# Turned maxima of the second units in the bank of the turned sums, and both statistics of a slot in its first half

### Which function is being tuned?

```python
x = L0_attn_x
x = x + _L0_attn_ref(_layernorm(x, axis=-1), L0_attn_Wq, L0_attn_Wk, L0_attn_Wv, L0_attn_Wo)
x = x + _L0_ffn_ref(_layernorm(x, axis=-1), L0_ffn_w_router, L0_ffn_w1, L0_ffn_w2, L0_ffn_bias)
```

### What was edited?

- The four products of `maxima_T` for units 2g + 1 write columns 384 to 511 of `o_ps` instead of `tail_ps`, and `shifts` reads them there. Units 2g stay in `tail_ps`.
- Before `maxima_T(2 * g + 1)` TensorE no longer waits for the residual of tile g - 2, the copied logits (slot 6) or the read counts (slot 1).
- In slot 5 TensorE waits for the copy of the first turned normed rows already before `maxima_T(2 * g + 1)`, and for the reduced maxima before it turns the second normed rows into `o_ps`.
- VectorE takes the statistics of a finished tile (now tile g - 3) in the first half of a slot before `small`, where they were in the second half with tile g - 2; the ones of later sequences come in the first half of every slot, after `small` and before `residual`.

```diff
--- before.py
+++ after.py
@@ -150,6 +150,8 @@
         hidden_ps = [sT_ps[:, i // 2, i % 2, :] for i in range(FC)]
         slotsT_ps = u_ps[:, :]
         y_ps = [o_ps, proj_ps]
+
+        maxima_ps = [tail_ps, o_ps]
 
         ld_qkv = sem("ld_qkv")
         ld_w = sem("ld_w")
@@ -661,7 +663,7 @@
             def shifts(u):
 
                 dve.wait_ge(s_maxT, u + 1)
-                nc.vector.tensor_reduce(negmax[:, :], tail_ps[:, MAXIMA:MAXIMA + P].rearrange("p (k q) -> p q k", q=32),
+                nc.vector.tensor_reduce(negmax[:, :], maxima_ps[u % 2][:, MAXIMA:MAXIMA + P].rearrange("p (k q) -> p q k", q=32),
                                         AX.X, ALU.max, negate=True).then_inc(s_negmax, 1)
                 dve.wait_ge(s_negmax, u + 1)
                 nc.vector.tensor_copy(negmax_hi[:, :], negmax[:, :]).then_inc(d_hi, 1)
@@ -832,10 +834,11 @@
 
 
                 g = b * TILES + t
-                if half == 1 and not (first and t < 2):
-                    dve.wait_ge(s_x2, g - 1)
-                    done = tile_stats((t - 2) % TILES, g - 2)
-                    if t == 1:
+                if half == 0 and not (first and t < 3) or g == NTILE - 1:
+                    at = g - 3 + half
+                    dve.wait_ge(s_x2, at + 1)
+                    done = tile_stats(at % TILES, at)
+                    if t == 2:
                         chain.mark(done)
                 if first and t < 2:
                     if t == 1 and half == 0:
@@ -844,9 +847,12 @@
                         done = tile_stats(t * TILES + i, (1 + t) * TILES + i)
                     if t == 1 and half == 1:
                         chain.mark(done)
-                elif t < 2 and half == 0 and b + 2 < BATCH:
+
+            def stats_ahead(b, t, first):
+
+                if t < 2 and not first and b + 2 < BATCH:
                     tile_stats(TILES + 6 + t, (b + 2) * TILES + 6 + t)
-                elif t >= 2 and half == 1 and b + 3 < BATCH:
+                elif t >= 2 and b + 3 < BATCH:
                     tile_stats(TILES + t - 2, (b + 3) * TILES + t - 2)
 
             def small(b, t, half, chain, route, old_route, first=False, last=False):
@@ -910,6 +916,7 @@
                 part_max(2 * g + 1)
                 gap(b, t, 0, chain, first)
                 small(b, t, 0, chain, route, old_route, first, last)
+                stats_ahead(b, t, first)
                 if not (first and t < 2):
                     residual(g - 2)
                 if not first and t == 6:
@@ -1075,7 +1082,7 @@
 
                 pe.wait_ge(s_kmax, u + 1)
                 for i in range(4):
-                    last = mm(tail_ps[STRIP * i:STRIP * (i + 1), MAXIMA:MAXIMA + P], kmax[:, u % 2, :], ident[:, :],
+                    last = mm(maxima_ps[u % 2][STRIP * i:STRIP * (i + 1), MAXIMA:MAXIMA + P], kmax[:, u % 2, :], ident[:, :],
                               start=True, stop=True)
                 last.then_inc(s_maxT, 1)
 
@@ -1162,12 +1169,8 @@
                     pe.wait_ge(s_k_sb, n)
                     normed_T(n, (t + 4) // 2 % PAIRS)
 
-                if left:
-                    pe.wait_ge(s_x2, g - 1)
-                    if t == 6 and not first:
-                        pe.wait_ge(s_lg_sb, b)
-                    if t == 1 and b > 1:
-                        pe.wait_ge(d_route, ROUTE_STEPS * (b - 2) + COUNTS_READ)
+                if t == 5 and not first:
+                    pe.wait_ge(s_xn2T_sb, 2 * (b - 1) + 1)
                 maxima_T(2 * g + 1)
                 pe.wait_ge(s_exp, 2 * g + 1)
                 if ahead:
@@ -1175,7 +1178,7 @@
                         pe.wait_ge(s_k_sb, b * PAIRS + (t + 1) // 2 + 1)
                     fill((t + 1) % TILES, 0)
                 if t == 5 and not first:
-                    pe.wait_ge(s_xn2T_sb, 2 * (b - 1) + 1)
+                    pe.wait_ge(s_negmax, 2 * g + 2)
                     normed_again_T(b, 1)
 
                 shifted(2 * g + 1)
```

### What does the profiler show before the change?

How to read it: one execution, slowest core, us unless ns; L and a number is a source line. 1 busy time by engine, 2 the same in 40 slices (tenths; PEclk the granted TensorE clock), 3 DMA queues, 4 the chain that set the end, 5 groups by cost and what they waited for, 6 DMA issues and landing times.

```text
span 904.4 us, 19175 instructions
## 1 busy us (share of the span) xinstructions
PE 761.4 (84%) x7456; PEld 545.6 (60%) x7458; DVE 514.2 (57%) x1560; ACT 449.9 (50%) x916; POOL 354.0 (39%) x317
## 2 busy tenths in 40 slices
PE   8899999999999999999999997303999789798880
PEld 3556566566566566566565564202899679687780
DVE  3887887887887887877887876500212121211210
ACT  3656585585585586585585562001444243243320
POOL 2000000023222222223223143553478778678777
PEclk9999999999998999999999996555999999899895
DMA  2951100010100110100100111113255454555433
GB/s 67 365 220 34 33 8 13 27 34 26 48 29 23 39 38 27 50 30 26 48 29 29 45 39 32 62 41 120 19 85 80 79 105 58 79 105 60 81 33 32
DMA packets 48578, 54.21 MB, mean 60 GB/s; under 512 B 6001, under 2 KB 37384, under 8 KB 47472
## 3 DMA queue, kind: packets, MB, share of 16 engines
q0 software_dynamic: 22528, 17.22, 13.5%
q1 hardware_dynamic: 25968, 35.86, 12.0%
HBM read 17.70 MB, written 31.59 MB: 54 GB/s over the span
## 4 chain that ended last, share of the span: by engine, by line
PE 30%; DVE 30%; issue 17%; POOL 16%; DMA 5%; POOLq 1%; ACT 1%; DVEq 0%; SPq 0%; ACTq 0%
POOL out L435 14%; DVE kmax L658 6%; PE u_ps L1094 5%; DVE moving L672 5%; PE tail_ps L1078 4%; PE sT_ps L1069 3%; DVE negmax L664 3%; DMA out<-y_sb,xg 3%; PE sT_ps L1086 3%; DVE negmax_hl L669 3%; DVE ctx_sb L684 3%; POOL slots_dram L353 2%; DVE negmax_hi L667 2%; PE tail_ps L1114 2%; PE o_ps L1103 2%
## 5 line engine op out<-in xcount | busy, mean ns | idle before, releaser
L435 POOL DMA_INDIRECT out<-y_sb,xg x128 | 198.3, 1549 | 82.3 <-DVE y_sb L1003 42.8
L353 POOL DMA_INDIRECT slots_dram<-send_rows,slot_id x112 | 110.2, 984 | 172.4 <-PE sT_ps L1086 144.3
L509 ACT ACTIVATE probsT<-sT_ps 128x1024 f32<-128x1024 f32 x128 | 132.1, 1032 | 72.3 <-PE sT_ps L1086 70.3
L658 DVE TRANSPOSE_TENSOR_REDUCE kmax<-sT_ps 128x32 f32<-128x1024 f32 x128 | 159.4, 1245 | 9.9 <-PE sT_ps L1069 9.6
L590 ACT ACTIVATE hT<-sT_ps 128x512 f32<-128x512 f32 x128 | 76.6, 598 | 145.2 <-PE sT_ps L1284 137.3
L1069 PE MATMUL sT_ps<-qbd,kT 64*128 64x256 f32 x1024 | 133.3, 380 | 0.0
L368 POOL TENSOR_TENSOR xbias<-x_sb,bias_sb 128x256 f32<-128x256 f32 x32 | 23.4, 731 | 280.1 <-PE sT_ps L1086 272.5
L1284 PE MATMUL sT_ps<-xT_hl,w_hl 128*128 128x512 f32 x384 | 105.5, 427 | 20.0 <-DVE xT_hl L990 20.0
L1069 PEld LDWEIGHTS sT_ps<-qbd,kT 64*128 64x128 f32 x1024 | 98.5, 191 | 9.8
L1284 PEld LDWEIGHTS sT_ps<-xT_hl,w_hl 128*128 128x128 f32 x384 | 75.7, 204 | 37.2 <-issue 13.2
L990 DVE TENSOR_TENSOR xT_hl<-u_ps,xT_hl 128x512 fp32r<-128x512 f32 x32 | 22.1, 689 | 109.7 <-ACT xT_hl L583 109.7
(11 more groups left out here) (135 smaller groups left out, 1090.0 us busy)
## 6 DMA issues: line engine op xcount, KB each, us to landing
slots_dram<-empty_rows SPq DMA_DIRECT2D x8, 1096.0 KB, 14.8
xg<-slots_dram SPq DMA_DIRECT2D x32, 274.0 KB, 4.3
out<-xbias SPq DMA_DIRECT2D x32, 128.0 KB, 1.8
w_sb<-in_L_ffn_w SPq DMA_DIRECT2D x16, 256.0 KB, 3.2
send_rows<-rows_sb SPq DMA_DIRECT2D x7, 548.0 KB, 3.1
out<-y_sb,xg POOLq DMA_INDIRECT x128, 3.3
slots_dram<-send_rows,slot_id POOLq DMA_INDIRECT x112, 2.4
out<-empty_rows SPq DMA_DIRECT2D x1, 1024.0 KB, 19.8
```

Source lines behind the costliest of these rows:

```text
L353: pool.indirect_dma_start(out=slots_dram, out_offset=bass.IndirectOffsetOnAxis(ap=slot_id[:, k, j:j + 1].bitcast(U32), axis=0), in_=rows[: ...
L435: pool.indirect_dma_start(out=out, out_offset=bass.IndirectOffsetOnAxis(ap=xg[:, r, 4 * c + k, ROW - 1:ROW].bitcast(U32), axis=0), in_=y_s ...
L509: nc.scalar.activation(probsT[:, gp].rearrange("p b k h q -> p (b k h q)"), sT_ps[:, gp].rearrange("p b c -> p (b c)"), ACT.Exp).then_inc( ...
L658: nc.vector.tensor_reduce(kmax[:, u % 2, :], sT_ps[:, u % 2].rearrange("p b (c q) -> p (b c) q", q=32), AX.X, ALU.max, apply_transpose=Tru ...
```

### How long did it take before?

| | before |
|---|---|
| median of 3 runs | 908.19 us |
| profiled execution, its time | 906.1 us |
| its span | 904.4 us |
| TensorE (PE) busy | 761.4 us (84%) |
| VectorE (DVE) busy | 514.2 us (57%) |
| ScalarE (ACT) busy | 449.9 us (50%) |
| GpSimd (POOL) busy | 354.0 us (39%) |
| mean granted TensorE clock | 0.925 |
| 320 to 395 us: PE, DVE, ACT busy | 70.59, 62.74, 51.33 us of 75 |

### What did the forecast say?

Attention's chain of waits was taken to alternate between VectorE and TensorE. Per sequence 3 x 0.54 + 1.5 - 1.1, about 2.0 us, makes 16 in eight; less a third to TensorE, about 11 net: 897 us, range 889 to 905.

### What happened to the run time?

New time over old: 0.9825, so faster.

| | before | after |
|---|---|---|
| median | 908.44 us (4 runs) | 892.80 us (4 runs, 891.55 to 894.11) |
| ratio to before | | 0.9825 (95% interval 0.9804 to 0.9846) |
| profiled execution: time, span | 906.1, 904.4 us | 891.55, 889.8 us |
| mean granted TensorE clock | 0.925 | 0.932 |

What follows compares the result with a forecast made beforehand.

Steps and rivals of the forecast that it cites:

- the main term: First halves of slots 0, 2 and 4: without TensorE's wait for the residual, 0.54 us each falls out per sequence.
- one of the two terms: Statistics moved to first halves: second halves lose 1.5 us a sequence, first halves gain 1.1.
- The step that failed: Statistics cost first halves about 0.9 us in slots 0, 2 and 4, some 0.2 in slot 7; free where VectorE waits.
- The way to the other side: Statistics fill first halves of slots 2, 3, 4, 7, delay residual and shifts 0.4 us each; TensorE absorbs savings: 912 us.
- its third: Attention stage: TensorE, close behind at about 94% busy, takes back perhaps a third of the 16 us gained.
- New waits: Slot 5's awaited copy and reduction end earlier, and the turned sums' bank is free in time, so no added wait binds.

### Why was the prediction right, and where it was not?

The time was forecast as 897 us (889 to 905) and measured as 892.8 us. The direction and the main term held; one of the two terms was wrong. A slot below is the work on one tile of 128 rows, eight to a sequence; its first half ends with the reduction of the maxima of its second unit.

- **The main cause, shown.** TensorE turned the maxima of every second unit only after the residual of an earlier tile was added, though it doesn't read it: both lay in one bank. With that wait put back into the changed kernel, and all else as changed, the kernel took 906.66 us against 892.80; with the bank changed and the wait dropped, and the statistics left where they were, 893.49. The wait is worth 13.9 us, nearly the whole gain of 15.6 (the medians of the kernel before differed by up to 1.2 us between measurements). In the chain of waits of a slot 2 the distance from residual to reduction went from 0.54 us (turn 0.47) to zero.
- **That the wait was there for the bank.** The Trainium skill, "PSUM — Partial Sum Buffer", section "PSUM bank collisions raise a hardware error", says that TensorE writing a bank while another engine reads it in the same 32 partitions is an error even in disjoint columns, and is fine in different banks. No run here let the two overlap in one bank; what the runs show is that the kernel runs without the wait once the product is in another bank, and that the new bank without dropping the wait gives nothing (906.66 us, against 907.24 before).
- **Where it pays.** Forecast: 0.54 us each in slots 0, 2 and 4, nothing in odd slots and slot 6, so 1.6 us a sequence and 13 us in eight. Measured with the bank changed and the wait dropped, and nothing else, in the sequences with full clock: 1.35, 1.36, 1.03, 0.85 and 0.82 us, about 8.7 us for eight. In the fifth sequence the first halves of slots 0, 2 and 4 became 0.36, 0.49 and 0.37 us shorter, and not 0.54, since TensorE's own products ahead of the turn were next in line; slot 6, forecast as nothing, gave 0.16; and slot 1 took 0.35 back, for no reason that the forecast had. That the sum came out a third lower, as the forecast allowed for TensorE, is in part luck. Compared with both statistics moved (the change against the same kernel with the wait back outside slot 6) the wait is worth more, 7.4 us in five sequences (2.45, 2.14, 1.21, 0.51 and 1.13), about 12 for eight, and the runs say about as much, 905.05 against 892.80 us. That it is dearer because the statistics then stand ahead of it is likely, but not shown.
- **The step that failed: what the statistics cost in the first halves.** Forecast: second halves lose 1.5 us a sequence, first ones gain 1.1 (about 0.9 in slots 0, 2 and 4, 0.2 in slot 7, nothing elsewhere), so some 3 us gained in eight. Moved alone, the statistics measured 1.0005 of the time before (0.9981 to 1.0029). In the fifth sequence the second halves did lose 1.60 us, as forecast. But the first ones gained 2.14: 1.11 in slots 0, 2 and 4, 0.38 in slot 7, and 0.39 and 0.25 in slots 1 and 3, which were forecast as free. In slots 3 and 7 TensorE had set the pace, and the two statistics made VectorE the later one: in slot 7 the half went from 4.03 to 4.41 us, which is all that slot 6's second half had saved. The dearest was slot 2, with 0.54 us: the first norm step there comes behind the statistic just taken and waits for it (1.46 us from the start of the partial maximum to that step instead of 1.16), and the second statistic is another 0.2. In slot 1 VectorE was idle before the reduction, a thing that came with the bank and wait alone as well. The forecast also counted both statistics in all eight sequences, while those of later sequences fill slots 2 to 7 in the first five only. The way to the other side that the prediction named, first halves delayed and the saving absorbed, was right about this part: it didn't decide the whole, as the dropped wait outweighed it.
- **One of the two statistics pays.** With the wait gone, the move of the finished tile's alone gave 888.70 us, 4.8 below the bank and wait alone, and 4.1 below the change (nearer 3 if the 1.2 us are taken off by which the kernel before differed between those two measurements). I had treated the two as one term. That moving the other one as well costs time is shown by the runs; why is shown in part only. It adds 0.11 and 0.20 us in the first halves of slots 0 and 2 of the fifth sequence, but from the first residual to the last sequence the two traces differ by 1.4 us, and by 3.07 in the last sequence, where the two kernels run the same instructions in the same order.
- **Sum.** 13 us and 3 us, less a third, made 11; measured 15.6. At full clock the wait was worth about 8.7 us by itself, as the forecast had it after its third, and the statistics nothing. What is beyond is not settled: the kernel before spent about 2.1 us more in a stretch at 1.2 GHz before 500 us that the changed kernel's trace doesn't have, and its last sequence, where both have such stretches, was 0.75 us longer. With the wait put back into the changed kernel the profiled run, its slowest, had three such stretches, some 5 us in all, so part of the 13.9 us may be the clock. Another 2.56 us lay behind the slots, where the code is equal and traces vary by 2.9 us.
- **New waits.** That the awaited copy and reduction in slot 5 wouldn't bind was right: the chain of the fifth sequence runs through TensorE's products there without a gap.

### What carries over to other kernels?

A semaphore that guards a bank rather than data is worth a look wherever its waiter feeds the engine that it waits for: here 0.5 us of round trip between two engines, three times a sequence, was 1.5% of the time, and a free range of columns in a bank that is idle at that moment removed it. Moving work from one half of a cycle into another pays only if the engine is the last in the half that loses it and not in the one that gets it: ask for each half which engine is next in line and how far behind, and what stands behind the work in its new place. Here 1.60 us left the second halves and 2.14 came into the first. Measure the halves apart, since steps that span two of them hide this. And two pieces moved together should be tried apart: one of these two alone gave 888.70 us, both 892.80.

### What did the runs show of the hardware that was not expected?

TensorE fell to 1.2 GHz for 3 to 7 us at a time in the middle of a stage in which it was about 94% busy. Eight such stretches lie between 20 and 500 us in the traces, and each began at the same place: between 0.5 us before and 0.3 us after the end of the second of two groups of eight router products, 8 columns each, that slots 5 and 6 hold. In the kernel before the groups ran at 271.34 (1.06 us for eight) and 273.71 (1.18), and the score products at 277.07 took 1.92 us instead of 1.03. The steps of slots 6 and 7 then took 10.78 and 10.06 us instead of 10.35 and 8.42. Such stretches came in one to three of the first seven sequences in each trace whose kernel waits outside slot 6, in one with the wait in slot 6 alone, and in none of the three that don't wait at all; one trace of each kernel is too little to say what brings them on. The runs of the kernel before spread over 8 us (903.4 to 911.9 in 18 runs), those of the kernel at 888.7 over 1.2 us (4 runs).

In slot 1, from the fourth sequence on, the reduction starts later than the turn ends. The chain of the changed kernel there:

```profile
226.64 0.43 PE proj_ps L1051 x2
227.07 0.94 PE o_ps L1085 x8
228.04 0.29 DVE negmax L666
```

The chain gives the turn 0.94 us, where it gives 0.40 in a slot 7. In the timeline its last product ends at 227.43, and VectorE is idle until 228.04: a gap of 0.6 us. It was 0.07 in every sequence of the kernel before, 0.4 with the bank and wait alone, and 0.3 to 0.4 with the statistics alone, so it needs neither the new bank nor the dropped wait. It takes back part of what the dropped wait gives (the step of slot 2 is 8.83 against 8.55 us before), and its cause stays open.
